# Per-group row maxima of a causal attention, and the norm ahead of a gated feed-forward layer: two rearrangements in a four-stage kernel

**Profiler page.** How to read it: one execution, slowest core, us unless ns; L and a number is a source line. 1 busy time by engine, 2 the same in 40 slices (tenths; PEclk the granted TensorE clock), 3 DMA queues, 4 the chain that set the end, 5 groups by cost and what they waited for, 6 DMA issues and landing times. The chain is left out here.

```text
span 1280.9 us, 22666 instructions
## 1 busy us (share of the span) xinstructions
PE 1011.3 (79%) x8430; PEld 657.5 (51%) x8430; DVE 741.9 (58%) x1158; ACT 610.3 (48%) x871; POOL 248.5 (19%) x279
## 2 busy tenths in 40 slices
PE   6457788788879999997838755748886986688878
PEld 4222333332457777776527753337774542477635
DVE  3687677776141111113566846768865757778665
ACT  2305666565634434443667533625553445355533
POOL 0000000000000000000006921166641012666320
PEclk8758989898869999999768978969998998699989
DMA  4421150000000000000000002012220021122201
GB/s 132 136 62 35 55 121 27 2 3 2 2 2 1 0 0 0 1 0 13 5 0 0 0 5 79 19 38 80 69 82 1 1 70 39 31 83 67 67 1 34
DMA packets 34339, 43.62 MB, mean 34 GB/s; under 512 B 11102, under 2 KB 20190, under 8 KB 34014
## 3 DMA queue, kind: packets, MB, share of 16 engines
q1 hardware_dynamic: 32196, 38.57, 10.5%
q10 hardware_dynamic: 2080, 4.19, 1.3%
HBM read 21.31 MB, written 4.19 MB: 20 GB/s over the span
## 5 line engine op out<-in xcount | busy, mean ns | idle before, releaser
L612 ACT ACTIVATE hd_probs<-hd_ring 128x1024 f32<-128x1024 f32 (+1 forms) x192 | 147.4, 811 | 117.1 <-PE hd_ring L537 77.8
L819 PEld LDWEIGHTS moe_ps<-early_moe_w,moe_hidden 128*128 128x128 f32 x1024 | 133.2, 192 | 57.6 <-issue 57.1
L863 ACT ACTIVATE moe_hidden<-moe_ps,moe_b 128x512 f32<-128x512 f32 x128 | 87.9, 687 | 129.7 <-PE moe_ps L808 129.7
L907 DVE SCALAR_TENSOR_TENSOR all_x<-moe_ps,moe_weight,all_x 128x128 f32 x128 | 36.0, 344 | 186.5 <-PE moe_ps L819 186.5
L630 DVE TENSOR_REDUCE hd_block_max<-hd_ring 128x2 f32<-128x1024 f32 x96 | 115.5, 1220 | 33.0 <-PE hd_ring L515 23.3
L819 PE MATMUL moe_ps<-early_moe_w,moe_hidden 128*128 128x128 f32 x1024 | 133.7, 275 | 0.0
L808 PE MATMUL moe_ps<-moe_xT,early_moe_w 128*128 x256 | 132.0, 603 | 0.0
L515 PE MATMUL hd_ring<-att_ka,att_qa 48*128 48x512 bf16 (+3 forms) x384 | 69.8, 378 | 36.1 <-PEq L57 17.7
L537 PE MATMUL hd_ring<-att_qa,att_ka 51*128 51x512 bf16 (+3 forms) x384 | 66.0, 360 | 28.4 <-DMA att_qa<-hd_max_parts 21.3
L1660 PE MATMUL lq_ps<-lq_wqkv,lq_hs 128*128 128x512 f32 x192 | 84.8, 603 | 3.6 <-POOL lq_hs L1638 3.6
L562 PE MATMUL hd_ot<-hd_probs,hd_v_pad 128*32 128x512 f32 (+3 forms) x768 | 87.2, 537 | 0.0
(11 more groups left out here) (320 smaller groups left out, 2144.1 us busy)
## 6 DMA issues: line engine op xcount, KB each, us to landing
lw_v_before<-la_v SPq DMA_DIRECT2D x64, 130.0 KB, 2.3
lw_v_now<-la_v SPq DMA_DIRECT2D x32, 260.0 KB, 2.4
att_parts<-prj_parts SPq DMA_DIRECT2D x24, 128.0 KB, 2.4
att_qa<-att_parts SPq DMA_DIRECT2D x96, 32.0 KB
early_moe_w<-L_ffn_W ACTq DMA_DIRECT2D x1, 2048.0 KB
la_turn<-c_local_turn SPq DMA_DIRECT2D x2, 1024.0 KB, 6.2
att_ka<-att_parts SPq DMA_DIRECT2D x16, 96.0 KB
lq_wqkv<-L_ffn_wqkv SPq DMA_DIRECT2D x6, 256.0 KB
```

Of the source, the lines that this page charges most:

```text
L612: act.activation(probs[:, n // 2 % A_PROBS, :, p, 0:w], ring[:, buf, :, 0:w], ACT.Exp).then_inc(free[buf], 1)
L819: mm = pe.matmul(ps[:, EO + e % 2, tl * P:(tl + 1) * P], hidden[:, k % 4, tl * P:(tl + 1) * P], g.moe_w2[:, e, c, :], start=(c == 0 and tl ...
L863: act.activation(hidden[:, k % 4, :], ps[:, k % 4, :], ACT.Gelu_apprx_tanh, bias=b1[:, e, c:c + 1]).then_inc(gelu_done[k % 4], 1)
```

**Old kernel.**

- median of 3 runs: 1280.48 us (1279.72 to 1282.49)
- the profiled execution: 1282.66 us, span 1280.9 us
- TensorE matmul (PE) busy: 1011.3 us, 79%
- VectorE (DVE) busy: 741.9 us, 58%
- ScalarE (ACT) busy: 610.3 us, 48%
- GpSimd (POOL) busy: 248.5 us, 19%
- granted TensorE clock, mean: 0.891 of full
- causal heads, 135 to 170 us: PE 26.27 us, DVE 21.96, ACT 19.30, clock 0.80
- causal heads, 205 to 240 us: PE 29.23 us, DVE 26.30, ACT 20.55, clock 0.90
- first feed-forward, 972 to 1020 us: PE 40.42 us, DVE 34.52, ACT 20.65, clock 0.89

**Reference program.**

```python
def _L0_attn_ref(x, ...):            # 16 heads of 8, both sequences
    scores = jnp.einsum('bhqd,bhkd->bhqk', q, k) * scale
    scores = jnp.where(causal[None, None], scores, -jnp.inf)
    att = jax.nn.softmax(scores, axis=-1)
    y = jnp.einsum('bhqk,bhkd->bhqd', att, v)
...
def _layer(x, ...):                  # two of them
    ...
    x = x + o @ wo
    h = shift_token(x)               # second half of the features comes from the token before
    mu = h.mean(-1, keepdims=True)
    var = h.var(-1, keepdims=True)
    h = (h - mu) / jnp.sqrt(var + 1e-05) * lg + lb
    h = h @ w1 + b1
    a, g = jnp.split(h, 2, axis=-1)
    h = a * jax.nn.gelu(g, approximate=False)
    x = x + h @ w2 + b2
```

**Patch.** In the causal heads, VectorE only negates the maxima. GpSimd splits them, and each part is sent as soon as it is there, by one DMA that writes the rows of both halves, so three DMAs for a group in place of six. `A_ORDER` has the same letters in another order: between T and the first E of the same group stood 4, 17, 10, 10, 12, 10, 12, 7 letters for groups 0 to 7, and stand 4, 19, 21, 21, 21, 21, 21, 13. The two loads of the experts' weights (2048 KB each) are issued at the first E of the last group, and were at that of group 2.

In the feed-forward part, VectorE takes bn_stats of both halves of each tile right after the windowed attention has added to it, inside that loop. A few operations on 128x32 values and six small matmuls with a shift matrix combine a half's statistics with those of the neighbouring token. x is normalised in the token layout, half by half, with two sets of factors, transposed, and copied with the shift to `hT`. The matmuls for mean and variance, the squares, and the 128x512 subtractions, reciprocals and products are gone. The gains are multiplied into w1 by ScalarE, by VectorE before. The transposes of groups 1 to 3 and their copies stand between the up projections. The addition of b2 to x on GpSimd waits for the last normalised tile, and waited for the transposes of x.

```diff
                 for grp in range(A_GROUPS):
-                    sp.wait_ge(max_split, 4 * (grp + 1))
                     slot = (grp // A_PER_SEQ) * (A_HEADS // 2) + 2 * (grp % A_PER_SEQ)
-                    for half in range(2):
-                        for part in range(A_MAXROWS):
-                            at = half * A_SIDE + A_ROWS + part
-                            sp.dma_start(qa[at:at + 1, slot:slot + 2, :].rearrange("p s t -> p (s t)"),
-                                         max_parts[16 * half:16 * half + 16, grp % 2, part, :]).then_inc(max_rows[grp % 2], 16)
+                    for part in range(A_MAXROWS):
+                        sp.wait_ge(max_split, 4 * grp + (1, 3, 4)[part])
+                        sp.dma_start(qa[A_ROWS + part::A_SIDE, slot:slot + 2, :].rearrange("p s t -> p (s t)"),
+                                     max_parts[:, grp % 2, part, :]).then_inc(max_rows[grp % 2], 16)
...
+                def split(grp, use):                                          # GpSimd
+                    if grp >= 2:
+                        pool.wait_ge(max_rows[grp % 2], MAX_IN * (grp // 2))
+                    pool.wait_ge(side_free, use + 1)
+                    pool.tensor_copy(max_parts[:, grp % 2, 0, :], neg_max[:]).then_inc(max_split, 1)
+                    pool.wait_ge(max_split, 4 * grp + 1)
+                    pool.tensor_tensor(max_rest[:], neg_max[:], max_parts[:, grp % 2, 0, :], ALU.subtract).then_inc(max_split, 1)
...
-                        if n == 0 and grp == 2:
+                        if n == 0 and grp == A_GROUPS - 1:
                             act.dma_start(g.moe_w1[:], d["L0_ffn_W1"].rearrange("e c f -> c e f")).then_inc(g.moe_in, 16)
...
                     dve.tensor_tensor(x, x, A[b][:, 0, 0:DIM], ALU.add).then_inc(added[b], 1)
+                    dve.wait_ge(added[b], c + 1)
+                    for half in range(2):
+                        dve.bn_stats(m.stats[:, half, bass.ds(c + b * SEQ_TILES, 1), :].rearrange("p o s -> p (o s)"),
+                                     x[:, half * DIM // 2:(half + 1) * DIM // 2])
...
-                pool.wait_ge(sh.turned, GROUPS)
+                pool.wait_ge(applied, 2 * TILES)
                 pool.tensor_tensor(r[:], r[:], m.b2[:].unsqueeze(1).broadcast_to([P, TILES, DIM]), ALU.add).then_inc(b2_added, 1)
...
-                def norm(n):
-                    at = bass.ds(n, 1)
-                    dve.wait_ge(std_ready, n + 1)
-                    dve.reciprocal(std[:, at, :], std[:, at, :]).then_inc(inverted, 1)
-                    dve.wait_ge(inverted, n + 1)
-                    dve.tensor_tensor(hn[:, at, :], centred[:, at, :], std[:, at, :], ALU.mult).then_inc(hn_ready, 1)
+                def apply(n):
+                    for tl in range(4):
+                        t = 4 * n + tl
+                        for half in range(2):
+                            cols_h = slice(half * HALF, (half + 1) * HALF)
+                            dve.tensor_scalar(xn[:, t, cols_h], r[:, t, cols_h], mean[:, half, t, :], rstd[:, half, t, :],
+                                              ALU.subtract, ALU.mult).then_inc(applied, 1)
...
+                apply(0)
                 dve.wait_ge(through_ready, 1)
                 dve.tensor_tensor(bias[:], ps[:, BIAS, 0:NB], cols[:, 0:NB], ALU.add).then_inc(bias_ready, 1)
...
+                copy_high(0)
+                apply(1)
+                apply(2)
...
                 gated(0, 0, 0)
-                norm(2)
+                apply(3)
```

More of the change, by code:

```diff
@@ L155 @@
 LOWEST = -3e38
[L157 to L161, removed]
+A_ORDER = ("SSSSSSSSSSSSSSSSSSSSTSSSSEESESWESESWESESWESESWESESWESEEWSEEWTESEWSESWESEBESEWEWSESWESBESWESESEWSESWE"
+           "SESWESESEEWSEEWTESESWWESBESEWESEWEWSEEWSESBESWESESWESESEWSESWESESEEWSEEWTESESWWESBESEWESEWEWSEEWSESB"
+           "ESWESESWESESEWSESWESESEEWSEEWTESESWWESBESEWESEWEWSEEWSESBESWESESWESESEWSESWESESEEWSEEWTESESWWESBESEW"
+           "ESEWEWSEEWSESBESWESESWESESEWSESWESESEEWSEEWTESESWWESBESEWESEWEWSEEWSESBESWESESWESESEWSESWESESEEWSEEW"
+           "TEEEWEWEEEWEWEEWEWBEEEWBEWEEWEEWEEWEEEWEEWEWEEEWEBEEWWWB")
 def attention_plan():
@@ L493, in _, with values @@
                 pool.wait_ge(v_set, 2)
-                for grp in range(A_GROUPS):
+                def values(grp):
                     if grp >= 2:
@@ L499, in _ @@
                                      v[:, tile:tile + SEQ_TILES, head:head + A_GROUP, :]).then_inc(v_ready, 1)
+                def split(grp, use):
[5 more added lines that the diff above has]
+                    pool.tensor_tensor(max_rest[:], neg_max[:], max_parts[:, grp % 2, 0, :], ALU.subtract).then_inc(max_split, 1)
+                    pool.wait_ge(max_split, 4 * grp + 2)
+                    pool.tensor_copy(max_parts[:, grp % 2, 1, :], max_rest[:]).then_inc(max_split, 1)
+                    pool.wait_ge(max_split, 4 * grp + 3)
+                    pool.tensor_tensor(max_parts[:, grp % 2, 2, :], max_rest[:], max_parts[:, grp % 2, 1, :],
+                                       ALU.subtract).then_inc(max_split, 1)
+                values(0)
+                values(1)
+                for item in A_PLAN:
+                    kind, grp, n = item
+                    if kind == "T":
+                        split(grp, A_SIDE_USE[item])
+                    elif kind == "B" and n == 1 and grp + 2 < A_GROUPS:
+                        values(grp + 2)
             @block.tensor
@@ L647, in split @@
                     dve.wait_ge(side_ready, use + 1)
-                    if grp >= 2:
-                        dve.wait_ge(max_rows[grp % 2], MAX_IN * (grp // 2))
+                    if grp:
+                        dve.wait_ge(max_split, 4 * grp)
                     dve.tensor_scalar(neg_max[:], side[0:MROWS, 0:P], -1.0, None, ALU.mult).then_inc(side_free, 1)
[L651 to L659, removed]
                 def outputs(grp, n, use):
@@ L1459, in stage_local @@
         mask = s.sb("mask", [P, SEQ_TILES, P], BF16)
+        g.shift = s.sb("shift", [P, 3 * P])
+        g.first = s.sb("first", [P, P])
         local_start(nc, g, d, r, mask)
@@ L1477, in _ @@
                 sp.dma_start(mask[:], d["c_local_mask"]).then_inc(mask_in, 16)
-                sp.wait_ge(mask_in, 16)
+                sp.dma_start(g.shift[:], d["c_shift"]).then_inc(mask_in, 16)
+                sp.dma_start(g.first[:], d["c_first"]).then_inc(mask_in, 16)
+                sp.wait_ge(mask_in, 16 * 3)
             @block.scalar
@@ L1585, in local_attention @@
         local_qkv(nc, g, d, r, t, m, layer)
-        local_windows(nc, g, r, mask, t, layer)
+        local_windows(nc, g, r, mask, t, m, layer)
 def local_qkv(nc, g, d, r, t, m, layer):
@@ L1698, in _, with local_windows @@
                 step(dve.reciprocal(t.rnorm[:], norm[:]))
-def local_windows(nc, g, r, mask, t, layer):
+def local_windows(nc, g, r, mask, t, m, layer):
     with Scope(nc, f"lw{layer}") as s:
@@ L2013, in local_mlp @@
         bias = s.sb("bias", [P, NB])
-        ones = s.sb("ones", [P, P])
         eps = s.sb("eps", [P, 1])
[L2016 to L2019, removed]
+        own = s.sb("own", [P, 2, TILES, 2])
+        gap = s.sb("gap", [P, 2, TILES, 1])
+        total = s.sb("total", [P, 2, TILES, 2])
+        rstd = s.sb("rstd", [P, 2, TILES, 1])
+        mean = s.sb("mean", [P, 2, TILES, 1])
+        start = s.sb("start", [P, BATCH])
+        xn = s.sb("xn", [P, TILES, DIM])
+        hT = s.sb("hT", [DIM, BATCH, SEQ + 1])
         gelu = s.sb("gelu", [P, D_HID_CHUNKS, BANK])
@@ L2022, in local_mlp @@
         ps = s.ps("ps", [P, 8, BANK])
-        sh = ShiftTokens(s, ps)
         GROUPS = TILES // 4
-        MEAN, VAR, OUT, COLS, BIAS = 4, 6, 6, 6, 7
-        consts = s.sem("consts")
+        HALF = DIM // 2
+        OTHER, COLS, BIAS, START, OUT = 0, 2, 3, 4, 6
+        eps_set = s.sem("eps_set")
+        table_set = s.sem("table_set")
         cols_ready = s.sem("cols_ready")
@@ L2031, in local_mlp @@
         gain_done = s.sem("gain_done")
[L2032 to L2035, removed]
+        own_ready = s.sem("own_ready")
+        other_ready = s.sem("other_ready")
         var_ready = s.sem("var_ready")
         std_ready = s.sem("std_ready")
-        inverted = s.sem("inverted")
-        hn_ready = s.sem("hn_ready")
+        start_ready = s.sem("start_ready")
+        applied = s.sem("applied")
+        turned = s.sem("turned")
+        start_turned = s.sem("start_turned")
+        start_copied = s.sem("start_copied")
+        low = s.sem("low")
+        high = s.sem("high")
+        b2_added = s.sem("b2_added")
         up_ready = s.sems("up_ready", D_HID_CHUNKS)
@@ L2045, in local_mlp @@
         stored = s.sem("stored")
+        vstep = s.sem("vstep")
         BASE = 1 if out is None else 2
@@ L2072, in _ @@
             def _(pe):
-                sh.tensor_turn(pe, r, g.ident)
                 pe.wait_ge(m.loaded, 16 * m.LOADS)
```

(111 more changed lines are left out.)

24 lines of the change are left out of this document (7 added, 17 removed).

**Effect.** Change in run time: -3.7%.

The median went from 1281.49 us (1279.72 to 1283.87, 4 runs) to 1236.03 us (1228.21 to 1238.37, 4 runs): ratio 0.9633, 95% interval [0.9594, 0.9672], 45.5 us less. The profiled execution was the fastest one, 1228.21 us with a span of 1226.4 us, against 1280.9 us before, so sums over the two traces come to 54.5 us; the 9 us above the difference of the medians are the luck of these two executions.

A forecast was written before the change was run, and what follows sets the result against it. TensorE was taken to set the pace in the causal heads. 14 us there plus 18 us from both feed-forward parts made 32 us less, forecasting 1248 us, between 1234 and 1264 us.

The forecast's parts named there:

- The rows' wait: Causal heads: TensorE's largest single wait, 21.3 us at seven of eight groups, longest 5.9 us; afterwards only group 0 waits.
- The heads' term: Causal heads: 17 us of waiting freed, part returning as waits for VectorE's maxima (8.2 us before), so 14 us gained.
- the rival: Causal heads: new order starves three score buffers, clock drops, 25 us lost, feed-forward head gains 10; 1295 us; slower, chance 0.04.
- The order was said to cover the rows: Causal heads, groups 1 to 6: 19 to 21 letters between T and first E; 21 letters, 12 us, cover the rows.
- the three DMAs to save about 2 us each time: Causal heads: three issues, the first sent early, shorten the over 5 us behind the split by about 2 us.
- The later load of the experts' weights: Load moved to the last group of the causal heads: it has tens of microseconds before its first use.
- Feed-forward head: Each feed-forward part, last addition to first up projection: 21.6 us before, estimated 9 us after.
- Body 3 us longer: Feed-forward body of 31 us: three groups of transposes and a later gating add 3 us together.
- GpSimd's later additions: Second layer's feed-forward part: GpSimd's two additions start later and may hold the first output by 1 us.
- the 18 forecast: Both feed-forward parts, head and body together: 9 us less a layer, 18 us for both.
- Statistics in the windowed loop: Windowed loop: about 0.4 us a tile on VectorE, which idles 1.33 us there for GpSimd, so free.

**Why the prediction held in the whole, and which of its terms was mis-sized.**

The kernel took 45.5 us less, 1281.49 to 1236.03 us; 32 us less, 1248 us in a range of 1234 to 1264 us, had been forecast. The direction and the two places of the gain were right; that the time fell inside the range, 2 us above its lower end, is owed to the width of the range, as the heads gave more than twice their term. The main cause is that TensorE no longer waits for the rows of the maxima in the causal heads, and with the waits the stretches at half clock behind them went: with three DMAs in place of six and nothing else changed the kernel took 1255.49 us beside 1280.57, 25.1 us less, its waits for rows falling from 21.3 to 3.5 us. The second cause is the new feed-forward part, which alone took the kernel from 1279.63 to 1264.99 us.

- **The rows' wait was the largest in the heads, and would go except at group 0.** Right: 21.3 us at seven groups before, 1.4 us at one group after.
- **The heads' term, 14 us, was mis-sized; the traces show 33.3 us.** Two parts of it failed. It took 17 us as freed and gave some back as waits for VectorE's maxima. The waits for rows fell by 19.9 us and nothing came back: the waits for VectorE's maxima, over all of TensorE's lines, were 13.7 us before and 12.4 after (8.2 and 5.7 us on the line forecast from), and TensorE's idle time in the heads fell by 21.2 us. Where VectorE kept the split, some did come back: 16.7 us with the new order alone, 17.3 us with three DMAs alone. And it left the clock out: the same 2633 matmuls took 222.1 us busy before and 210.0 after, 12.2 us more, as TensorE ran at 1.2 GHz (granted 0.50) for some 3 to 10 us after each of the six waits behind group 0, and for 3 us more at about 151 us. The trace of before had this in plain sight, as a granted clock of 0.80 to 0.95 in the heads; the prediction used it for the rival and not for the sum.
- **The order was said to cover the rows, the three DMAs to save about 2 us each time.** The order does cover them: alone it took 24.9 us off. But it was not needed. The path from the negated maxima to the first matmul that uses their rows became 2.6 us shorter for group 0 (6.4 to 3.8 us), just the usual wait of 2.6 to 2.9 us, and the early split on GpSimd with three DMAs, the old order kept, took 29.9 us off. In the heads of the traces that is 31.7 us of the 33.3, which leaves 1.6 us to the new order and the moved load together, less than executions differ. Adding the gain of both would have counted the same waits twice.
- **The later load of the experts' weights has time enough.** Right, as the stages from the heads' end to the last stage took 422.5 us before and 420.5 after, and worth nothing alone: moved by itself it measured 0.9983 [0.9955, 1.0011], since its collision with the rows moved from group 2 (5.9 us) to the last group (7.0 us). In the final kernel the last group's rows were issued from 283.95 us and the load at 289.43 us, and no wait for them is left.
- **Feed-forward head, 21.6 to 9 us.** It became 10.3 us, 1 us over the estimate. The longest wait in it is VectorE's 2.48 us for the small shift matmuls, at a mean granted clock of 0.65 over the head. And 21.6 us had been taken for both layers, while the second layer's head was 20.1 us before.
- **Body 3 us longer, and 1 us for GpSimd's later additions.** It became 2.3 us longer in the first layer and 2.7 in the second (the body, put at 31 us, was 36.4 and 37.7 us before). In the second layer VectorE waited 5.45 us for GpSimd, but TensorE's longest pause behind it was 1.06 us. Together the parts took 115.8 us before and 99.5 after, 16.3 us against the 18 forecast; the feed-forward change alone measured 14.6 us between the medians, interval 11.3 to 22.8.
- **Statistics in the windowed loop for free.** Right: two took 0.35 us where VectorE had idled 1.33 us for GpSimd, its waits for GpSimd in the first layer's loop fell from 26.0 to 19.5 us, and the loops' stages went from 192.9 and 192.4 us to 192.3 and 190.0.
- **The rival, buffers starved by the new order at 1295 us,** did not come: with the order alone the clock was 1.00 from 108 us to the end of the heads.

It stays open what exactly decides whether a short wait brings half clock, and whether the new order adds anything once the path is short. The 1.2 GHz was seen behind all six later waits of the kernel before, and nearly all of it went in each kernel whose waits went; but one stretch, from about 151 to 155 us, stood behind other pauses, and two like ones, at about 149 and 214 us, stayed with three DMAs alone. That a wait alone lowers the clock, with the work around it unchanged, was not tried.

**What to carry to other kernels.**

Price a recurring wait of the busiest engine by what follows it as well as by its length: here 21.3 us of waits came with 12.2 us of slower matmuls, to be read from the granted clock in windows of 2 us. Where small rows go out one DMA after another ahead of a wait, count the issues on that queue first: halving them shortened the path by 2.0 us and took 25.1 us off the kernel, sending earlier alone shortened it by 0.8 us and took off nothing that can be measured. When two changes attack the same wait, each may take nearly all of it, so don't add them; and a bulk load that shares the moment with such rows is not cured by moving it to another group with the same moment.

**What the runs showed of the hardware that was not expected.**

- A wait of 1.30 us was followed by 10 us at half clock (granted 0.50 from about 291 to 301 us), and the same wait in three more kernels with six DMAs, 1.30 to 1.41 us, by 10 us each time; waits of 2.6 to 2.7 us were followed by 3 to 6 us. Waits of the same kind in other kernels left it at 1.00: 0.24 us at 180.84 and 237.08 us and 0.74 us at 292.67 us with the early split and three DMAs, and 1.25 us at 297.93 us with three DMAs alone; with the early split and six, one of 0.84 us at 222.19 us was followed by 0.50.
- An issue of one row took a median of 589 ns on the queue; one that writes two rows with twice the bytes (8 KB in place of 4) took 496 ns, so half the issues held the queue for less than half the time.
- A load of two times 2048 KB on ScalarE's queue stretched the landing of a 4 KB row on the other queue from 1.8 to 6.7 us (7.7 us in the kernel with the early split and six DMAs).
